# A transformer block on one core: the key tile first, small loads on ScalarE's queue, x early, dequantisation in four parts

### Which function is being tuned?

```python
def attn(x, wq, wk, wv, wo):            # 16 query heads, 4 key heads of 128; values of 16
    q, k = rope(x @ wq), rope(x @ wk)
    v = x @ wv
    # each row sees the last 64 keys and the first 32 of its sequence
    p = softmax(q @ k.T / sqrt(128) + mask)
    return (p @ v) @ wo

def ffn(x, ...):                        # weights as 4-bit integers with a scale for each 64
    dequant = lambda q, s: (q.astype(float32) - 7.5) * repeat(s, 64, axis=1)
    h = relu(x @ dequant(w_up_q, up_scale).T + b_up + x @ up_a @ up_b)
    return h @ dequant(w_down_q, down_scale).T + b_down + h @ down_a @ down_b

x = x + layernorm(attn(layernorm(x), wq, wk, wv, wo))
x = x + layernorm(ffn(layernorm(x), ...))
```

### Which lines change?

The first key tile is projected ahead of the first two query tiles, in every chunk's list. SyncE's first loads are put in another order (wk ahead of wq0, the second table behind the masks), the loads of wo, biases, scales and low-rank factors are issued by ScalarE at the start of its program, the last part of wq is loaded behind the first key windows, and the second chunk's x is loaded in the prologue. `w_hi`/`w_lo` count the weights in the new order of `WSEQ`. The integers of both network weights are loaded and dequantised in halves, with a semaphore for each half; the second weight's load no longer stands behind `keep_keys(c, 2)`; the jobs `wt` and `wd` move up by a slot or so, and `wu` goes through the halves in the order in which they come.

```diff
-    11: [(NEXT, ("xn", 1)), (LAST, ("down", 0)), (NEXT, rope("q", 0, 0))],
-    12: [(LAST, ("down", 1)), (NEXT, rope("q", 0, 1)), (NEXT, rope("k", 0))],
+    11: [(NEXT, ("xn", 1)), (LAST, ("down", 0)), (NEXT, rope("k", 0))],
+    12: [(LAST, ("down", 1)), (NEXT, rope("q", 0, 0)), (NEXT, rope("q", 0, 1))],
...
 SETUP_JOBS = {4: [("wt", 0)], 6: [("wu", 0)], 7: [("wu", 1)], 8: [("wu", 2)],
-              9: [("wu", 3)], 10: [("wt", 1)], 11: [("wd", 0)], 12: [("wd", 1)], 13: [("wt", 2), ("wd", 2)], 14: [("wd", 3)]}
+              9: [("wu", 3), ("wt", 1)],
+              10: [("wd", 0)], 11: [("wd", 1)], 12: [("wt", 2)], 13: [("wd", 2)], 14: [("wd", 3)]}
...
-        WSEQ = ["wq0", "wk", "wv", "wq1", "wq2", "wq3", "wo"]
+        WSEQ = ["wk", "wq0", "wv", "wq1", "wo", "wq2", "wq3"]
...
-        before_job = [{0: "wq0", 2: "wk", 5: "wv", 8: "wq1"}.get(i) for i in range(len(PROLOGUE))]
-        after_slot = {0: "wq2", 1: "wq3", 2: "wo"}
+        high_at = {0: ("wk", "wq0"), 4: ("wv",), 8: ("wq1",)}
+        low_at = {0: ("wk",), 2: ("wq0",), 4: ("wv",), 8: ("wq1",)}
+        after_slot = {0: "wo", 1: "wq2", 2: "wq3"}
...
             def setup_loads():
                 load_x(0, False)
                 sp.dma_start(id32[:, :], ident32).then_inc(ld_w["ident"], 16)
+                sp.dma_start(wk_st, wk.rearrange("(k p) n -> p k n", p=P)).then_inc(ld_w["wk"], 16)
                 load_wq(0)
                 load_tables(0)
-                load_tables(1)
-                sp.dma_start(wk_st, wk.rearrange("(k p) n -> p k n", p=P)).then_inc(ld_w["wk"], 16)
                 sp.dma_start(wv_st, wv.rearrange("(k p) n -> p k n", p=P)).then_inc(ld_w["wv"], 16)
                 load_wq(1)
                 sp.dma_start(mfull[:, :], mask01).then_inc(ld_w["mask"], 16)
                 sp.dma_start(id16[:, :], ident16).then_inc(ld_w["mask"], 16)
                 sp.dma_start(mband[:, :], mask2).then_inc(ld_w["mask"], 16)
-                for r in range(REP):
-                    sp.dma_start(wo_st[...], wo...)
-                sp.dma_start(bup[:, :], ...)
-                sp.dma_start(bdn[:, :], ...)
-                sp.dma_start(scu, ...)
-                sp.dma_start(scd, ...)
-                sp.dma_start(upa_st, ...)
-                sp.dma_start(dna_st, ...)
+                load_tables(1)
                 load_wq(2)
-                load_wq(3)
+                load_x(0, True)
...
-                sp.dma_start(deq.bitcast(I32)..., up_q...).then_inc(ld_w["upq"], 16)
+                for h in range(2):
+                    sp.dma_start(deq[:, h, :].bitcast(I32)..., up_q...[h]).then_inc(ld_w["upq"][h], 16)
...
-            def setup_loads_last():
-                sp.wait_ge(done["wu"], 4)
-                sp.dma_start(deq.bitcast(I32)..., down_q...).then_inc(ld_w["downq"], 16)
+            def setup_loads_last(h):
+                sp.wait_ge(done["wu"], 2 * h + 2)
+                sp.dma_start(deq[:, h, :].bitcast(I32)..., down_q...[h]).then_inc(ld_w["downq"][h], 16)
...
-                if body == FIRST:
-                    load_x(c, True)
-                else:
+                if body != FIRST:
                     reload_x(c, 0, body)
...
                 key_pairs(c, 3, half)
+                if body == FIRST:
+                    setup_loads_last(0)
+                    setup_loads_last(1)
                 if half == 0:
                     keep_keys(c, 2)
-                if body == FIRST:
-                    setup_loads_last()
-                else:
+                if body != FIRST:
                     store(c, 0)
...
             setup_loads()
             key_pairs(0, 0, 0)
+            load_wq(3)
             first_values(0, 0)
...
         def _(act):
+            def small_loads():
+                for r in range(REP):
+                    act.dma_start(wo_st[...], wo...)
+                act.dma_start(bup[:, :], ...)
+                act.dma_start(bdn[:, :], ...)
+                act.dma_start(scu, ...)
+                act.dma_start(scd, ...)
+                act.dma_start(upa_st, ...)
+                act.dma_start(dna_st, ...)
...
-            for plan, name in zip(prologue, before_job):
-                if name:
+            small_loads()
+            for i, plan in enumerate(prologue):
+                for name in high_at.get(i, ()):
                     split_weight(name)
                 item(-1, plan)
...
-            def dequant(n):
+            def dequant(n, h):
...
-                    if body == FIRST and n == 5:
-                        dequant(0)
-                    if body == FIRST and n == 10:
-                        dequant(1)
+                    if body == FIRST and n in (5, 7):
+                        dequant(0, n // 2 - 2)
+                    if body == FIRST and n in (10, 12):
+                        dequant(1, n // 2 - 5)
...
-                    if body == FIRST and n == 3:
-                        pool.wait_ge(w_lo, len(WSEQ))
+                    if body == FIRST and n == 2:
+                        pool.wait_ge(w_lo, WSEQ.index("wo") + 1)
                         G.memset(scratch[:, 2048:3584], 0.0).then_inc(padded, 1)
```

More of the change, by code:

```diff
@@ L88 @@
     ("q", 3, 2), ("q", 3, 3)]]
-SETUP_JOBS = {4: [("wt", 0)], 6: [("wu", 0)], 7: [("wu", 1)], 8: [("wu", 2)],
-              9: [("wu", 3)], 10: [("wt", 1)], 11: [("wd", 0)], 12: [("wd", 1)], 13: [("wt", 2), ("wd", 2)], 14: [("wd", 3)]}
+SETUP_JOBS = {4: [("wt", 0)], 6: [("wu", 0)], 7: [("wu", 1)], 8: [("wu", 2)], 9: [("wu", 3), ("wt", 1)],
+              10: [("wd", 0)], 11: [("wd", 1)], 12: [("wt", 2)], 13: [("wd", 2)], 14: [("wd", 3)]}
 PROLOGUE = [job for n in range(SLOTS) for job in JOBS[n] if job[0] == NEXT]
@@ L186, in build @@
         wo_st = scratch[:, 3200:3712].rearrange("p (k n) -> p k n", k=2)
-        deq = scratch[:, 0:2048]
+        deq = scratch[:, 0:2048].rearrange("p (h n) -> p h n", h=2)
         upb_st = scratch[:, 2048:3072]
@@ L249, in build @@
         ld_w = {k: sem(f"{k}_loaded") for k in ("wk", "wq0", "wq1", "wq2", "wq3", "wv", "wo", "ident", "mask",
-                                                 "small", "upq", "downq", "rank")}
+                                                 "small", "rank")}
+        ld_w |= {k: [sem(f"{k}{h}_loaded") for h in range(2)] for k in ("upq", "downq")}
         w_hi = sem("weights_high")
@@ L415, in setup_loads @@
                 sp.dma_start(mband[:, :], mask2).then_inc(ld_w["mask"], 16)
-                for r in range(REP):
[L418 to L426, removed]
+                load_tables(1)
                 load_wq(2)
-                load_wq(3)
+                load_x(0, True)
             def setup_loads_late():
                 sp.wait_ge(w_lo, len(WSEQ))
-                sp.dma_start(deq.bitcast(I32).rearrange("p (k n) -> p k n", k=HC),
-                             up_q.rearrange("(k p) n -> p k n", p=P)).then_inc(ld_w["upq"], 16)
+                for h in range(2):
+                    sp.dma_start(deq[:, h, :].bitcast(I32).rearrange("p (k n) -> p k n", n=D),
+                                 up_q.rearrange("(h k p) n -> h p k n", h=2, p=P)[h]).then_inc(ld_w["upq"][h], 16)
                 sp.wait_ge(padded, 1)
@@ L437, in setup_loads_late @@
                 sp.dma_start(dnb_st[0:RANK, :], down_b).then_inc(ld_w["rank"], 16)
-            def setup_loads_last():
-                sp.wait_ge(done["wu"], 4)
-                sp.dma_start(deq.bitcast(I32).rearrange("p (k n) -> p k n", k=KC),
-                             down_q.rearrange("(k p) n -> p k n", p=P)).then_inc(ld_w["downq"], 16)
+            def setup_loads_last(h):
+                sp.wait_ge(done["wu"], 2 * h + 2)
+                sp.dma_start(deq[:, h, :].bitcast(I32).rearrange("p (k n) -> p k n", k=KC),
+                             down_q.rearrange("(k p) (h n) -> h p k n", h=2, p=P)[h]).then_inc(ld_w["downq"][h], 16)
             def reload_x(c, f, body=None):
@@ L665, in job @@
                         pe.wait_ge(ld_w["rank"], 32)
-                        pe.wait_ge(deq_done, 1)
-                    k, hh = n // 2, n % 2
+                    hh, k = n // 2, n % 2
+                    pe.wait_ge(deq_done, hh + 1)
                     pe.matmul(to[:, :], upa_t[:, k * P:(k + 1) * P], upb_st[:, hh * 512:(hh + 1) * 512],
@@ L670, in job @@
                     for i in range(4):
-                        t = deq.rearrange("p (k n) -> p k n", k=HC)[:, 4 * hh + i, k * P:(k + 1) * P]
+                        t = deq[:, hh, i * D + k * P:i * D + (k + 1) * P]
                         mm = pe.matmul(to[:, i * P:(i + 1) * P], t, id32[:, :], start=False, stop=True,
@@ L676, in job @@
                         pe.wait_ge(taken["wt"], 2 + n // 2)
-                    if n == 0:
-                        pe.wait_ge(deq_done, 2)
+                    pe.wait_ge(deq_done, 3 + n // 2)
                     for i in range(2):
@@ L683, in job @@
                         for o in range(KC):
```

(30 more changed lines are left out.)

### Where does the old version spend its time?

One profiled execution on the slowest core, in us unless ns is written; L12 is line 12 of the kernel. 1 busy time (PEld: TensorE's weight loads), 2 busy tenths in 40 slices (PEclk: granted clock), 3 DMA queues, 4 the chain that ended last, 5 costly groups with the idle time before them and its releaser, 6 DMA issues.

```text
span 865.3 us, 17857 instructions
## 1 busy us (share of the span) xinstructions
PE 750.1 (87%) x5922; PEld 660.6 (76%) x5922; DVE 600.8 (69%) x1289; ACT 553.5 (64%) x1274; POOL 467.1 (54%) x443
## 2 busy tenths in 40 slices
PE   4668779879997999979997999989998999799566
PEld 3456668769886989769786889778886989689456
DVE  5467457875787768776687768876787676875444
ACT  4455547675866866776767776776767676684232
POOL 2344423675657745775567654774667554774121
PEclk9879989999999999999999999999999999999678
DMA  6241201300232112200232122200341113100100
GB/s 210 54 119 27 69 27 29 78 14 1 58 76 51 22 48 46 63 14 1 64 77 47 22 49 58 50 14 1 66 106 18 16 25 69 38 14 14 48 1 25
DMA packets 133517, 39.63 MB, mean 46 GB/s; under 512 B 117392, under 2 KB 131616, under 8 KB 133424
## 3 DMA queue, kind: packets, MB, share of 16 engines
q1 hardware_dynamic: 133424, 38.44, 19.9%
HBM read 15.11 MB, written 4.19 MB: 22 GB/s over the span
## 4 chain that ended last, share of the span: by engine, by line
PE 52%; ACT 18%; DVE 14%; issue 9%; POOL 3%; DMA 2%; SPq 2%; ACTq 0%; DVEq 0%; POOLq 0%
PE ring L580 37%; PE ps_s L543 7%; ACT turned L798 5%; ACT prob L772 4%; ACT turned L797 3%; PE ps_t L553 3%; ACT scratch L839 3%; DVE nmax L900 3%; DVE qrot L1019 2%; DVE st L945 2%; DVE p_l L904 1%; POOL rstd L1184 1%; DMA xa<-in_L_attn_x 1%; ACT p_h L779 1%; PE ps_v L569 1%
## 5 line engine op out<-in xcount | busy, mean ns | idle before, releaser
L1159 POOL TENSOR_TENSOR turned<-turned,cs 128x512 f32<-128x512 f32 x160 | 205.5, 1292 | 169.3 <-ACT turned L798 169.0
L772 ACT ACTIVATE prob<-ps_s,nmax 128x128 f32<-128x128 f32 x512 | 146.3, 370 | 104.3 <-DVE nmax L900 104.0
L1019 DVE TENSOR_TENSOR qrot<-ring,cs 128x512 f32<-128x512 f32 x128 | 88.3, 690 | 100.0 <-ACT turned L798 99.1
L797 ACT ACTIVATE turned<-ring 64x512 f32<-64x512 f32 x160 | 95.2, 595 | 88.6 <-PE ring L580 85.4
L543 PE MATMUL ps_s<-kall,qrot 128*128 128x128 f32 x1024 | 144.7, 285 | 0.0
L543 PEld LDWEIGHTS ps_s<-kall,qrot 128*128 128x128 f32 x1024 | 128.9, 196 | 0.5
L580 PE MATMUL ring<-xt_h,wq_h 128*128 128x512 f32 x256 | 110.5, 431 | 5.7 <-DVE xt_l L1039 4.0
L1184 POOL TENSOR_TENSOR rstd<-vareps,minus_half 128x2 f32<-128x2 f32 (+1 forms) x56 | 42.2, 753 | 122.5 <-DVE vareps L955 122.4
L1164 POOL TENSOR_TENSOR x_l<-scratch,x_h 128x512 fp32r<-128x512 f32 x56 | 71.9, 1285 | 60.0 <-DVE x_h L1051 60.0
L580 PE MATMUL ring<-xt_l,wq_h 128*128 128x512 f32 x256 | 103.8, 405 | 0.0
L580 PE MATMUL ring<-xt_h,wq_l 128*128 128x512 f32 x256 | 103.4, 404 | 0.0
(11 more groups left out here) (113 smaller groups left out, 1739.6 us busy)
## 6 DMA issues: line engine op xcount, KB each, us to landing
kall<-kall SPq DMA_DIRECT2D x160, 64.0 KB, 2.3
vwin<-vnat SPq DMA_DIRECT2D x144, 38.2 KB, 1.9
xa<-in_L_attn_x SPq DMA_DIRECT2D x8, 512.0 KB, 4.3
scratch<-in_L_attn_x SPq DMA_DIRECT2D x16, 256.0 KB, 2.9
out<-scratch SPq DMA_DIRECT2D x16, 256.0 KB, 2.1
scratch<-in_L_attn_wq SPq DMA_DIRECT2D x4, 512.0 KB, 4.6
oall<-oall SPq DMA_DIRECT2D x14, 128.0 KB, 2.4
cs<-in_tables SPq DMA_DIRECT2D x2, 512.0 KB, 6.9
```

The costliest lines, as they stand in the source:

```text
L772: e = nc.scalar.activation(prob[:, n % 2, k, :], ps_s[n % 2][:, k, :], ACT.Exp, bias=nmax[:, n % 2, k:k + 1])
L797: nc.scalar.activation(turned[0:64, n % 2, :], ps[64:128, :], ACT.Copy)
L1019: V.tensor_tensor(rotated(n), in_blocks(tile, ring[bank][:, :]), in_blocks(tile, cs[:, (half + label) % 2, 0, :]), ALU.mult).then_inc(take ...
L1159: G.tensor_tensor(turned[:, n % 2, :], turned[:, n % 2, :], cs[:, (half + label) % 2, 1, :], ALU.mult).then_inc(sin_done, 1)
```

### What were the times without the change?

| | |
|---|---|
| median of 3 runs | 865.94 us (865.91 to 866.72) |
| the profiled execution, its own time | 867.13 us |
| its span in the trace | 865.3 us |
| PE busy in the span | 750.1 us (87%) |
| VectorE, ScalarE, GpSimd busy | 600.8, 553.5, 467.1 us |
| mean granted TensorE clock | 0.954 |

### Did it help?

New time over old: 0.9879, so faster.

The changed kernel takes 856.93 us (median of 4 runs, 854.97 to 857.46) where the kernel before takes 866.33 us beside it. The ratio is 0.9879, with a 95% interval of 0.9851 to 0.9908: faster by 1.2%, or 9.4 us by the medians. The forecast was 852, between 845 and 860.

The account below looks back on a forecast made before the run. From the third to the 113th microsecond PE's waits, not any engine's work, bound the kernel; afterwards PE's pace does. The sum 4 + 3.8 + 1.8 + 6 + 2 - 3.6 = 14.0 us gave 852 us, between 845 and 860.

Parts of the forecast that it names:

- The gains that the prediction added up: Prologue and first chunk: 4 for key windows, 3.8 for second x, 1.8 and 6 for dequantisations, 2 for clock.
- the charge for ScalarE: Prologue: ten small loads, 9.5 us of SyncE's time, cost only 2 us, ScalarE being idle until the weights landed.
- The key windows: Ahead of the first scores: issuing them before the last query load removes nearly all of PE's 4.62 us idle: 4.
- The second x: Middle of slot 1, first chunk: the early load removes VectorE's 3.8 us wait, with the probability chain behind it: 3.8.
- The two dequantisations: First chunk: halving work ahead of the first product saves 1.8 of PE's 3.6; earlier second load saves 6 of 7.5.
- TensorE's clock: After such a wait PE runs at a lower clock, 0.83 against 1.00; removing the waits gains 2 us.
- Waits behind the removed ones: A charge of 1.6 us for waits that come up once the removed ones are gone.
- What is saved early stays saved: After the 113th microsecond the kernel runs near PE's pace, so early savings should last to the end.
- strongest way to the other side: x and key weights held up 8 us, seven later chunks lose 1.5 each, half the waits return: 870; slower 0.05.

### Why was the prediction right in direction and too large in size?

The change makes the kernel 9.4 us faster (866.33 to 856.93), where 14 were forecast; 856.93 lies inside the range of 845 to 860. The main cause of the gain is that PE and VectorE no longer stand waiting in the first chunk: with only the early second x and the dequantisation in four parts the kernel is already 13.7 us faster (867.76 to 854.04). With the key tile first as well, and nothing issued by ScalarE, it takes 848.45 us. The main cause of the shortfall is ScalarE's issuing of the small loads, which takes back 8.5 us (848.45 to 856.93).

The gains that the prediction added up come to 17.6 us, and without ScalarE's issuing the change measures 18.7 (867.17 to 848.45; 17.8 by the ratio). That this sum fits so well is in part luck: the second dequantisation gave less than forecast (3.7 for 6), and a wait of 2.2 us that went away was not in the forecast at all.

- **The step that failed: the charge for ScalarE.** The prediction said that ScalarE was idle until the weights landed, so that ten more loads at the start of its program would cost 2 us. The prediction set 9.5 us of issuing, as SyncE had needed, against the 7.5 us for which ScalarE was idle. The loads cost 8.5 us in the changed kernel (7.3 when each kernel is taken relative to the runs of the kernel before beside it) and 9.8 when added alone to the kernel before (867.17 to 876.99). On ScalarE the issuing lasted not 9.5 us but 15.1, from 0.76 to 15.9. The activation table's load of 1.28 us, which lay hidden at 0.75 before, came behind it, the first weight split moved from 7.58 to 17.20, and the first projection from 13.22 to 21.38.
- **Why the issuing took that long.** Two of the ten issues took 4.29 and 4.26 us, both right behind a load of 1024 small pieces (a bias in pieces of 4 bytes, scales in pieces of 16). With only these two loads moved to SyncE the same two issues took 0.48 and 0.45 us, ScalarE split its first weight at 7.25, and the kernel took 849.71 us. So it was not the number of loads, nor by itself the weights that kept the DMA engines busy at the same time. Nor was it SyncE issuing beside ScalarE: the second of the two ran from 9.29 to 13.55, and SyncE issued nothing between 7.7 and 22.5. The sign stood in the kernel before, where SyncE needed 2.31 and 1.86 us for these two:

```profile
10.80 2.31 SPq L422 DMA_DIRECT2D bdn<-in_L_ffn_b_down  x1
...
13.85 1.86 SPq L424 DMA_DIRECT2D scratch<-in_L_ffn_w_down_scale  x1
```

  Why they took about twice as long on ScalarE, and what the queue does in that time, no row shows.
- **The key windows (the copies of the keys that the scores read), forecast 4.** The mechanism was right: PE's wait of 4.62 us for them ahead of the first scores is gone. Putting the key tile second again cost 5.6 us by the medians, 4.0 by the ratios, and brought the wait back with 5.0. By the traces 1.6 us of this loss lie in a later stretch in which PE ran at a lower clock (see the clock below). In the changed kernel the gain can't be seen, since the late prologue hides it: the first scores start at 37.44 where they started at 37.36.
- **The second x, forecast 3.8.** Against the kernel before the early load gave about 3.3 us: VectorE's maxima, one for each slot, lie 5.57 us apart from slot 1 to slot 2 instead of 8.91. Loaded late in the changed kernel it cost 6.1 us, about the 6.3 us for which VectorE then waited. That wait is longer than the 3.8 of the kernel before because in the new order of SyncE's loads x is then issued 3.4 us later (49.38 against 46.03).
- **The two dequantisations, forecast 1.8 and 6.** Undone together they cost 9.6 us. PE's first wait fell from 3.6 to 1.2 us, a gain of 2.4. The second fell from 7.5 to 3.8, a gain of 3.7 where 6 were forecast: the load no longer ends last, but VectorE's own queue does. The chain that ended last, in the changed kernel (start us, us, what):

```profile
92.43 0.69 DVE qrot L1023
93.12 0.60 DVE nmax L905
93.72 0.60 DVE p_l L909
94.32 0.29 DVE osum L920
94.63 0.26 DVE rsum L935
...
95.29 1.29 DVE scratch L999 x2
...
96.71 1.19 PE ring L672 x2
```

  The dequantisation (L999) stands behind a cosine product, the maxima, the low probabilities and the sums of its slot, and the product that needs it (L672) was moved a slot up. In the kernel before VectorE waited 6.4 us for that load at this place:

```profile
DVE scratch L996 <- DMA scratch<-in_L_ffn_w_down_q: 6.4, 1, 6.4
```

- **A gain that the prediction missed.** In the kernel before PE waited 2.2 us at 127.7 for ScalarE's copy of a transposed factor, since the transpose and the product on it stood in one slot:

```profile
PE ring L681 <- ACT scratch L831: 2.2, 1, 2.2
```

  The change puts the transpose a slot earlier; the wait is gone and 3.2 us of lead appear between these two slots. The forecast had read the new list of jobs only for the dequantisation.
- **TensorE's clock, forecast 2.** The forecast took a lower clock to come with a wait. One stretch behind the first dequantisation shows what it costs: 39 matmuls without a pause, from VectorE's maxima of slot 6 to those of slot 7 (length, busy time by engine, granted clock; the kernel before, then the changed one).

```profile
75.51:82.02 6.51, 6.51 (x39) 5.24 (x38) 3.52 (x8) 3.25 (x8) 1.82 (x2) 0.74 0.00 0
71.43:76.32 4.89, 4.89 (x39) 4.00 (x38) 3.54 (x9) 3.14 (x8) 2.45 (x3) 1.00 0.07 10
```

  The clock is worth 1.6 us here: 0.74 is a mean of TensorE's two levels (1.2 and 2.4 GHz), 1.00 is the upper one throughout. PE had waited 3.65 us before the first stretch and 1.25 before the second. But with the small loads on SyncE and the key tile second, PE waited only 1.24 us there, and the same 39 matmuls still took 6.52 us at 0.74. So the length of the wait alone does not decide it, and this gain can't be put down to the removed wait. Later the window from 100 to 120 us went from a granted clock of 0.83 to 1.00 and that from 80 to 100 from 1.00 to 0.92, as the second wait moved from one to the other. Over the whole span the mean went from 0.954 to 0.962, and PE's busy time for the same 5922 matmuls from 750.1 to 745.7 us. This fits a gain of 2 us or more, but no run separates it from the waits.
- **Waits behind the removed ones, charged 1.6.** Not shown. The early x and the new dequantisation cost 6.1 and 9.6 when undone one at a time and gain 13.7 together, 2 us less. But the 6.1 holds 2.5 us of wait that the kernel before did not have (6.3 against 3.8), which is enough for that difference.
- **What is saved early stays saved.** This premise held: the changed kernel's maxima come 11.56 us earlier in slot 14 of the first chunk and still 10.56 earlier in the last slot of the last. The prediction's strongest way to the other side wanted 1.5 us of loss in each of the seven later chunks; all seven together lost 1.0. It also wanted x and the key weights held up by some 8 us. They were not: PE's first products on x start at 9.87 instead of 9.84, and the key weights had landed by 7.7, 5.8 us after their issue. The 8 us came another way, by ScalarE's late split. (Its figures do not add up to the 870 that it gives: 866 + 8 + 7 x 1.5 is 884.5, or 877.5 less the 7 that it takes off.)

There is a rule on either side of the failed step. The Trainium skill, "Perfetto Trace Analysis", section "DMA Optimizations", says that spreading DMAs over the engines that can issue them may help where generating descriptors is the bottleneck. SyncE did issue without a pause from 7.26 to 16.78 us in the kernel before. But with the rest of the change made and the loads left on SyncE, SyncE's queue held 0% of the chain that ended last, so there was nothing to relieve; the spreading put 2% on ScalarE's queue and cost 8.5 us. The Trainium skill, "DMA: Bandwidth & Descriptors", section "Issuing engines are not separate DMA queues", says that issuing from several engines saves only the sequencer's time to initiate a DMA, which is usually small relative to the DMA itself. In this trace it was not small for all: eight of the ten issues took 0.5 to 1.8 us each, but two took 4.29 and 4.26, of the 10.9 and 7.1 us from their issue to the landing.

### What carries over to other kernels?

Before DMA issues are moved to a compute engine, read what that engine does first and when, and charge the whole issuing to its first work; an engine that waits for a load in the profile is not free if the issuing may outlast the load. Keep loads of many small pieces off a queue on which anything needed soon stands behind them: here moving two of ten gave back 7.2 of the 8.5 us (856.93 to 849.71). And read a new list of jobs for every pair of jobs that it pulls apart, since a transpose and its use in one slot cost a wait (2.2 us here) that no row of the dequantisation names.

### What did the runs show of the hardware?

- An issue right behind a load of 1024 pieces of 4 or 16 bytes took 4.29 and 4.26 us on ScalarE's queue, 5.83 and 3.66 in another kernel, and on SyncE's queue 4.38 and 3.25 in one kernel, 2.31 and 1.86 in another, while the first weights were being loaded. Most other issues of the prologue took 0.4 to 1 us. The time shows up on the issue behind, not on that of the load itself (0.48 and 0.65 in the changed kernel).
- A load can be through its issue long before it has landed: in the changed kernel the down bias, 128 KB, was issued in 4.29 us and landed 10.9 us after its issue. The Trainium skill, "Perfetto Trace Analysis", section "DMA Instruction — HWDGE (DVE, Sync)", says that the profiled time of such an instruction covers the lock on the descriptor generator and the generating, and not the movement of the data; the two numbers agree with it.
- The automatic load of the activation table stands directly ahead of the first activation and therefore behind DMA issues that come earlier in ScalarE's program: at 15.91 us instead of 0.75, with 1.28 us each time.
- Behind a wait of the same length PE's clock need not be the same: after 1.24 or 1.25 us the same 39 matmuls ran at a granted clock of 1.00 in 4.89 us in the changed kernel, and at 0.74 in 6.52 us in the kernel with the key tile second and the small loads on SyncE (one execution each).
